# Six indirect gathers under way in place of four, each on a landing semaphore of its own

### Which function is being tuned?

```python
scores = jnp.where(mask, -jnp.arange(N), -inf)      # mask = A != 0
vals, idx = jax.lax.top_k(scores, 25)               # the first 25 neighbours of each node
feats = x[idx]                                      # their rows, -inf where there are fewer
agg = feats.max(axis=2)                             # max over the neighbours
agg = jnp.where(degree <= 25, jnp.maximum(agg, 0.0), agg)
out = relu(concat([x, agg]) @ W + b)
y = layernorm(x + out)
```

### What was edited?

One number is changed. With it the program has six landing semaphores in place of four, GpSimd waits for the gather six before, and each combine waits for the last six gathers of its group.

```diff
--- before.py
+++ after.py
@@ -26,7 +26,7 @@
 FAR = 13
 MORE = S - FAR
 KEPT = 16
-UNDER_WAY = 4
+UNDER_WAY = 6
 BEFORE_MORE = 8
 EARLY = 8
 WORD = 8
```

### Where does the old version spend its time?

One profiled execution on the slowest core, in us unless ns is written; L12 is line 12 of the kernel. 1 busy time (PEld: TensorE's weight loads), 2 busy tenths in 40 slices (PEclk: granted clock), 3 DMA queues, 4 the chain that ended last, 5 costly groups with the idle time before them and its releaser, 6 DMA issues. The chain is left out here.

```text
span 2855.8 us, 45795 instructions
## 1 busy us (share of the span) xinstructions
PE 2267.3 (79%) x12832; PEld 1734.2 (61%) x12832; DVE 2259.1 (79%) x4807; ACT 1556.3 (54%) x3186; POOL 1781.4 (62%) x1861
## 2 busy tenths in 40 slices
PE   4885788758874888888887888848888888888885
PEld 2664566546663666666665666636666666666664
DVE  3886888868875888888886888858888888788886
ACT  7563465536553555556554555626565656556641
POOL 3666566556565566566656666666665666666775
PEclk9998899879987999999998999979999999999997
DMA  5566666566666566667775666675666676666664
GB/s 203 144 157 128 139 157 175 135 114 162 138 167 115 135 167 139 181 147 162 146 161 146 164 144 163 164 123 146 158 156 164 156 154 147 159 148 164 153 110 88
DMA packets 143745, 427.22 MB, mean 150 GB/s; under 512 B 34993, under 2 KB 54850, under 8 KB 126018
## 3 DMA queue, kind: packets, MB, share of 16 engines
q0 software_dynamic: 82176, 224.50, 43.6%
q1 hardware_dynamic: 61250, 199.20, 19.7%
HBM read 405.28 MB, written 16.78 MB: 148 GB/s over the span
## 5 line engine op out<-in xcount | busy, mean ns | idle before, releaser
L425 POOL DMA_INDIRECT got<-in_x,index x1664 | 1725.3, 1037 | 1019.1 <-issue 521.1
L687 PE MATMUL near_ps<-heads,hot 128*128 128x256 f32 x5920 | 1466.3, 402 | 82.8 <-DVE got L803 77.8
L687 PEld LDWEIGHTS near_ps<-heads,hot 128*128 128x128 f32 x5920 | 1187.0, 203 | 358.2 <-DVE got L803 139.6
L803 DVE TENSOR_TENSOR got<-near_ps,got 128x1024 f32<-128x1024 f32 (+2 forms) x632 | 750.6, 1188 | 161.9 <-PE near_ps L687 156.0
L469 ACT ACTIVATE flag<-out_ps 1x1 int32<-1x1 f32 x128 | 20.5, 160 | 745.6 <-PE out_ps L643 737.5
L535 ACT ACTIVATE got<-near_ps 128x1024 f32<-128x1024 f32 x128 | 131.1, 1024 | 422.2 <-PE near_ps L687 422.2
L625 PE MATMUL out_ps<-top,ones_col 128*1 128x1 f32 x256 | 24.2, 164 | 343.9 <-DVE y L925 336.5
L789 DVE TENSOR_SCALAR hot<-val 127x128 f32<-127x128 f16 (+7 forms) x896 | 283.2, 391 | 0.0
L523 ACT ACTIVATE far<-val,beyond 128x128 bf16<-128x128 f16 (+7 forms) x488 | 253.6, 589 | 0.1
L625 PEld LDWEIGHTS out_ps<-top,ones_col 128*1 128x1 f32 x256 | 11.0, 81 | 394.7 <-DVE y L925 371.4
L509 ACT ACTIVATE sign<-adj_sb 128x2048 bf16<-128x2048 int32 x128 | 242.8, 1897 | 0.0
(11 more groups left out here) (123 smaller groups left out, 2231.8 us busy)
## 6 DMA issues: line engine op xcount, KB each, us to landing
adj_sb<-in_adj_turned SPq DMA_DIRECT2D x128, 1024.0 KB, 6.0
xx_sb<-in_x_both SPq DMA_DIRECT2D x128, 256.0 KB, 6.7
got<-in_x,index POOLq DMA_INDIRECT x1664
out<-result SPq DMA_DIRECT2D x128, 128.0 KB, 5.7
heads<-in_x_near SPq DMA_DIRECT2D x8, 1536.0 KB, 9.8
hot<-vacant SPq DMA_DIRECT2D x80, 12.0 KB
got_more<-in_x,index_more POOLq DMA_INDIRECT x48, 6.1
w_sb<-in_L_gnn_W SPq DMA_DIRECT2D x1, 512.0 KB, 11.4
```

The source lines that it names most:

```text
L425: pool.indirect_dma_start(out=to, out_offset=None, in_=x_rows, in_offset=bass.IndirectOffsetOnAxis(ap=at, axis=0)).then_inc(landed, 16)
L687: mm = pe.matmul(near_ps[:, buffer_of(a, k), s - k * ROUND:s - k * ROUND + 1, :], hot[:, a.i, s * P:(s + 1) * P], heads[:, a.side, c, None ...
L803: dve.tensor_tensor(got[:, a.i, FAR:FAR + n, :], near_ps[:, buffer_of(a, k), 0:n, :], got[:, a.i, FAR:FAR + n, :], ALU.max).then_inc(near_ ...
```

### How fast was the old version?

| | |
|---|---|
| median of 3 runs | 2859.93 us |
| lowest, highest | 2842.84, 2865.08 us |
| profiled execution, its own time | 2857.51 us |
| its span, first to last instruction | 2855.8 us |
| TensorE, VectorE busy | 2267.3 us (79%), 2259.1 us (79%) |
| GpSimd, ScalarE busy | 1781.4 us (62%), 1556.3 us (54%) |
| mean granted TensorE clock | 0.904 |

### What was predicted before the run?

The limit of four holds back GpSimd's gathers, costing time where VectorE waits at L912, mostly cushioned by its ring with TensorE. 2857.5 - 27 + 8 = 2838.5 us, 2841 us against the median; range 2806 to 2876 us.

### Faster or slower?

Faster: a run takes 0.74% less time than it did.

| kernel | median of 15 runs | lowest to highest | profiled execution | its span |
|---|---|---|---|---|
| four under way | 2859.93 us | 2842.84 to 2871.60 | 2857.51 us | 2855.8 us |
| six under way | 2837.29 us | 2829.80 to 2842.33 | 2835.28 us | 2833.5 us |

The ratio is 0.9926, with a 95% interval of 0.9914 to 0.9938: 0.7% less time. The forecast was 2841 us. The two profiled executions lie 22.2 us apart, close to the 22.6 us between the medians, so their profiles may be set against each other.

The account below looks back on a forecast made before the run.

Parts of the forecast that it names:

- (1) Pace: GpSimd's gather stream: waiting for the gather six before lets it run ahead until agg_ready, removing nearly all 35 L912 waits.
- (2) L912 at a fifth of its length: VectorE's gather waits at L912: each microsecond costs 0.21 us, so 37.3 us of them give back 8 us.
- The turn of the second pair: Turn of the second pair of graphs, where GpSimd is late at the drain: 3 us gained (bounds 1.8 and 8.4).
- the flagged tile: Tile waiting for 12 further gathers: an earlier GpSimd takes 2 us off the longest wait, 24.9 us; the rest stays.
- (2) The stretch from 2525 us: L912 waits in the stretch from 2525 us, where steps are shorter: half, 6 us gained (bounds 2.5 and 11.9).
- rival C: Near matmuls after the wait for y: low clock slows them in 40 more tiles, 58 us, to 2899 us; chance 0.08.
- (2) The last five tiles: L912 waits in the last five tiles, VectorE less busy: 8 us gained of 11.1 (bounds 2.3 and 11.1).
- (3) The added waits: Two more landing waits per combine, costly ahead of L899: 8 us lost (0 to 18), 3 of the 18 in written-out tiles.
- L803's waits: VectorE's wait for near rows at L803: to rise from 156.0 us by 20 us or more.
- A: Waits for gathers come back in full, near matmuls moving to full clock: 2797 to 2825 us, taken as 2810; chance 0.22.
- B: DMA engines, not the limit, set the pace; only the added waits' cost is left: 2868 to 2878 us; chance 0.18.

Follow-up runs that it names:

- E1: Six landing semaphores and six waits per combine, but GpSimd still waits for the gather four before, against the kernel before: 2857.90 us, ratio 0.9998.
- E3: Limit five and five semaphores, against the kernel before with four: ratio 0.9911.
- E5: Limit three and three semaphores, against the kernel before with four: 3146.58 us, ratio 1.0923.
- E9: The changed kernel (six under way) repeated unaltered on another chip, against the kernel before: 2836.26 us, ratio 0.9916.
- E10: The changed kernel plus a 0.29 us VectorE operation on constants just ahead of L899, a repeat of E8: 2858.92 us, ratio 0.9997.
- E2: The changed kernel with combine_early's landing waits moved ahead of find, behind mark_cells; against the kernel before: 2786.27 us, ratio 0.9755.
- E11: The kernel of E2 repeated on the chip of E9, against the kernel before: 2793.15 us, ratio 0.9754.
- E8: The changed kernel plus a 0.29 us VectorE operation on constants just ahead of L899; against the kernel before: 2853.10 us, ratio 0.9912.
- E7: The kernel of E2 plus a 0.29 us VectorE operation on constants just ahead of L899; against the kernel before: 2823.74 us, ratio 0.9814.

### Why was the prediction right, and which terms were not?

The time was right to 4 us, and the mechanism is shown: E1 has the waits without the pace and gains nothing, E3 to E5 put the step between four and five. The terms are another matter. Pace and waits were 27 us of gain and 8 us of loss; they measured 21 to 27 and about nothing (-5 to +4). The waits were taken too large, and the gain in its sum was right or a little too large. Inside the gain two terms were off and cancelled: one stretch gave nothing for its 6 us, and the last five tiles gave 14 for their 8. So some of the 4 us is luck.

- **(1) Pace.** Right. It is `agg_ready` and the bare step that hold GpSimd now; 59.1 us of landing waits are left.
- **(2) L912 at a fifth of its length.** Right where it was read: the bound block gave 4.7 us for the 19.2 us of wait in it, a price of 0.25 for my 0.21; E9 (163.3 us) gives 0.24. The turn of the second pair took 70.9 us from L912 of t = 15 to the third L912 behind it, for 73.8 (2.9 less, 3 forecast; but E1, at the pace of four, took 68.7 us, so this isn't shown to be the pace's), the flagged tile 56.1 for 57.8 (1.7 less, 2 forecast).
- **(2) The stretch from 2525 us: the gain did not come.** I had -6 us (bounds -2.5 to -11.9), and it came to +4.7, and +1.4 in E9. The waits at L912 went, 10.6 us from one L912 to the other, and VectorE's waits at L803 and L930 took their place: 23.9 us for 8.8 (20.6 in E9). TensorE was busy 5.1 us longer at a lower clock, 1.4 us in E9. That looks like rival C, but E1 took 224.6 us here at a clock of 0.97 with four under way, so a loss beyond the missing gain isn't shown to be the change's. Over the whole span near matmuls over 4.5 us are no more frequent than before (55 of 124 before, 50 after, 54 in E9): the clock is not what decides here.
- **(2) The last five tiles: too small.** I had 8 us with 11.1 as the most. It was 14.2. E9 gave 14.8, and E1, with the same two waits more and the pace of four, gave nothing (96.7 us), so this is the pace's. L912's waits came back in full here, and my bound counted them alone. VectorE's waits at L803 went from 6.0 us (2741 to 2855 us) to 4.1 (2738.5 to 2833 us), the clock from 0.89 to 0.96, and 23.3 us of idle time to 9.7: where every engine has idle time a late stream can delay all of them, and the idle time, not one line's wait, is the upper bound.
- **(3) The added waits: cost nearly right, price wrong.** The gap grew to 0.58 us as the register rows said, and not at all where thresholds are constants, where I had put 3 us. But I took 0.21, the price of a wait at L912, as one end for a delay ahead of L899, and 8 us as a middle. L912 lies behind `y`, with TensorE already released; L899 lies ahead of it. A delay there costs 0.84 (E10). At that price 0.15 x 96 = 14.4 us would cost 12 us, and E1 measures none. That bound tiles swallow it, since GpSimd sets their pace anyway, isn't shown.
- **L803's waits** were to rise by 20 us and rose by 7.4; the rest went to `rstd`, up by 34.0 us. Behind `y` VectorE stands in two places for TensorE's and ScalarE's part of one chain, and I had named one.
- **The rivals.** A asked for free blocks under 162 us; it was 162.45, and 163.1 in E9. What A rested on, near matmuls that move to full clock, did not come with the change (39 and 32 of 124 for 53). It came with the moved waits (109 and 110), and E2's 2786 us are beyond A's 2797. B is out by E1 to E3 and by L912, which waits no more. C would need more slow matmuls than before, and there are none.

The best kernel is E2's: 2786.27 and 2793.15 us in two groups, 2.5% less than before. Its 43.1 us over the change are less than the 56.3 us by which its gaps are shorter, and also less than the 71 us by which its near matmuls are; how much of them came through each stays open. Open too is why the first 16 tiles take 4 to 7 us more after the change, where 0.15 x 16 = 2.4 us stand in the gaps, and the next 16 nothing more.

### What carries over to other kernels?

A limit on transfers under way is a pace: latency over limit against what the consumer needs, and with the latency of the slow transfers, not of the middle one. Past the point where they cross nothing more is to be had (five, six and eight were alike), and below it the loss is steep (9% for three). Price a wait by what stands behind it, not by its length: a delay ahead of the value that another engine wants cost 0.84 of itself here, a wait behind that value a fifth to a quarter, and where all engines had idle time all of it. Before reading a few microseconds out of one place of a profile, look at a second execution of the same kernel. When a stream has become early, look for the waits that it no longer needs at their late place: moving them gave here about twice what the pace had given.

### What did the runs show that I had not expected?

- Waiting costs even when nothing is late. Moving `combine_early`'s waits ahead of `find` closes a gap of 0.58 us per tile and takes 1.5% off the changed kernel (E9 against E11), although by the semaphore events the rows had landed over 11 us before in 125 of 128 tiles. The near matmuls got faster with it, so not all of the 1.5% need be the gap's.
- Two of three chips agree on the kernel before (2859.0, 2858.6 us), and the third takes 2878.2. One kernel on both kinds, E8 and E10, took 2853.10 on that third chip and 2858.92 on the other: it isn't slower there. So a ratio to the kernel before moves by 0.85% from chip to chip (0.9912, 0.9997), and fine comparisons hold within one group only. I suspect the gathers' latency, to which only the kernel with four is sensitive; no run shows it.
- The same 16 near matmuls take 3.62 or 5.07 us by the granted clock behind the wait for `y`, and the gap ahead of L899 goes with how many are fast: of 124, 109 at a gap of 0.04 us, 87 at 0.24 (E7), 32 to 40 at 0.58 to 0.79 (E8 to E10, the change), but 53 at the 0.43 of the kernel before. Why the short gap brings them to full clock stays open.
